# Row statistics of even batches one half later, row loads ahead of moves, and one load ahead of a subtraction, in a fused attention and experts kernel

## The chip, the cores and the metric

The kernel runs on one core of a Trainium2 chip, with five engines that each work through a queue of their own in order: TensorE (PE), VectorE (DVE), ScalarE (ACT), GpSimd (POOL) and SyncE (SP). They wait for one another by semaphores. The metric is the device time of one execution in microseconds.

## The reference

A block with a residual stream `x` of 16 batches of 128 tokens and 256 features. First cross attention: 16 heads of 64, keys and values from the context and from the batch itself, so 256 keys for 128 queries. Then a layer of experts: a shared one and the best of eight for each token.

```python
xn = layer_norm(ctx) * ln1_w + ln1_b
lat = (layer_norm(layernorm(x)) * ln2_w + ln2_b) * (1 + cond) + cond
q = lat @ Wq.T
k, v = split(concat(xn, lat) @ Wkv.T)
x = x + softmax(q k^T / 8) v @ Wo.T        # by head
x = x + experts(layernorm(x))              # shared expert, and the best of 8
```

All matrices are float32. The kernel splits each operand into a rounded high part and the rest (`_hi` and `_lo` in its names), and makes a product of three matmuls.

## The kernel before

The attention part takes one batch after the other; each batch has two halves of eight heads. Batch 0 to 2 and the first half of 3 are written out, then a loop of five rounds follows, and the end is written out again. A round is four halves, by their functions on VectorE: `odd_half_1(2i+3)`, `even_half_0(2i+4)`, `even_half_1(2i+4)`, `odd_half_0(2i+5)`. The order on each engine is written by hand, and every engine has functions of the same names.

In a half, TensorE makes the logits, then value products of the batch before, keys, queries and values. VectorE takes the row maxima (`row_max`, L1003); ScalarE the exponentials (`exps`, L768); VectorE the inverse sums (`inverse_sums`, L1010); ScalarE normalises (L777); VectorE transposes the probabilities (`transpose_blocks`, L1015); SP moves them to PT by twelve transfers (`move_probs`, L422), and POOL by four more (`keep_probs`, L555). The loop takes the queries of two batches together (`pair_unit` on TensorE, `pair_hi` on ScalarE, `pair_lo` on VectorE).

The inputs of batch n go this way, with one buffer at each step:

- SP loads its context and latents into RC and RX (`load_rows`, L392 and L393), when `norm_rows(n-1)` has read them;
- VectorE takes the statistics (`norm_stats`, L927 to L932); POOL makes the inverse deviation RS (`norms`, that is `rstd`, L530 and L532); VectorE normalises (`norm_rows`, L940 and L941) and transposes (`transpose_inputs`, L945);
- SP stores the result to `turned` (`store_inputs`, L408); POOL loads it back in another order into INT (`load_inputs`, four transfers, L371);
- VectorE scales it into KVF (`modulate`, L960 and L962); ScalarE makes the high part (`kv_hi`, L719; `next_hi`, L737, for the latents of the next pair) and POOL the low part by a subtraction (`kv_lo`, L537; in `odd_half_1` the QIN subtraction, L576).

The wait that ties TensorE to VectorE in `odd_half_1` stands in `pair_unit`: the unit 0 writes a bank that the first `o_lo` (L1020) reads, the unit 1 one that the second reads.

```python
if u == 1:
    pe.wait_ge(v_ol, 2 * e - 2)
```

`residual` (L1039) adds the projected output to the residual and takes its statistics (L1030, L1033); TensorE's value products of the next half wait for its sum.

Of the kernel before, what the change touches and what calls it, by code (L numbers as in the profile page):

```python
# [156 lines left out]
def attention_part(nc, a, mem):  # L157
# [4 lines left out]
    with ctx:  # L162
# [202 lines left out]
        def load_inputs(engine, n):  # L365
            engine.wait_ge(d_turned, 16 * n)
            if not isinstance(n, int) or n > 1:
                engine.wait_ge(v_kvf, n)
                engine.nop(nofuse=True)
            for j in range(4):  # L370
                engine.dma_start(INT[QUADS[j], :, :],  # L371
                                 turned[:, 128 * j:128 * (j + 1)].rearrange("(i a) f -> a i f", i=4))\
                      .then_inc(d_int1 if isinstance(n, int) and n == 1 else d_int, 16)
# [8 lines left out]
        def _(sp):  # L382
            def one(t, n):
                return t[n] if isinstance(n, int) else t[bass.ds(n, 1), :, :].rearrange("a p d -> (a p) d")

            def load_rows(n):
                if not isinstance(n, int) or n:
                    sp.wait_ge(v_xn1, n)

                ctx_n, x_n = (a["first"][i] if isinstance(n, int) and n == 0 else one(a[name], n)  # L390
                              for i, name in enumerate(("ctx", "x")))
                sp.dma_start(RC[:, :], ctx_n).then_inc(d_rows, 16)  # L392
                sp.dma_start(RX[:, :], x_n).then_inc(d_rows, 16)  # L393
# [11 lines left out]
            def store_inputs(n):  # L405

                sp.wait_ge(v_cxn, n)
                sp.dma_start(turned, CXN_ALL).then_inc(d_turned, 16)  # L408
# [15 lines left out]
            def batch(n, rows=True, first=False, second=False, last=False):  # L424
                if first:
                    store_inputs(1)
                if rows:
                    load_rows(n + 2)
                if first:
                    load_inputs(sp, 1)  # L430
                    load_late()
                move_probs(n, 0)
                if not first:
                    load_residual(n - 1)
                    if not second:
                        store_sum(n - 2)
                if rows:
                    store_inputs(n + 2)
                if not last:
                    move_probs(n, 1)  # L440

# [27 lines left out]
                    sp.dma_start(rows, ZERO).then_inc(d_zero, 16)  # L469

            def even_half_0(n):
                if isinstance(n, int):
                    load_rows(n + 2)
                load_rows(n + 3)
                store_inputs(n + 2)
                move_probs(n, 0)
# [38 lines left out]
        def _(pool):  # L515
# [11 lines left out]
            def rstd(lo, n, var_ready, ve_sem, done, count):  # L527

                pool.wait_ge(var_ready, count)
                pool.tensor_tensor(VE[:, lo:lo + n], MV[:, lo:lo + n, 1], EPST[:, 0:n], ALU.add).then_inc(ve_sem, 1)  # L530
                pool.wait_ge(ve_sem, count)
                pool.tensor_tensor(RS[:, lo:lo + n], VE[:, lo:lo + n], MHALF[:, 0:n], ALU.pow).then_inc(done, 1)  # L532

            def kv_lo(n, par):

                pool.wait_ge(a_kvh, n + 1)
                pool.tensor_tensor(KVL[par][:, :, :], KVF[par][:, :, :], KVH[par][:, :, :].bitcast(FP32),  # L537
                                   ALU.subtract).then_inc(p_kvl, 1)

            def norms(n):  # L540
                rstd(0, 2, v_mv, p_ve, p_rs, n + 1)
# [23 lines left out]

            def half_0(b, par):
                keep_probs(b - 1, 1)
                kv_lo(b + 1, 1 - par)
                if par == 1:
                    load_inputs(pool, b + 2)  # L570
                rstd(3, 1, v_mv3, p_ve3, p_rs3, b - 1)

            def odd_half_1(b, n):
                keep_probs(b, 0)
                pool.wait_ge(a_qin, n)
                pool.tensor_tensor(QIN[1][:, :, :], KVF[1][:, :, P:KEYS], QIN[0][:, :, :].bitcast(FP32),  # L576
                                   ALU.subtract).then_inc(p_qin, 1)
                norms(b + 3)

            def even_half_1(b):  # L580
                keep_probs(b, 0)
# [341 lines left out]
        def _(dve):  # L923
            def norm_stats(n):

                dve.wait_ge(d_rows, 32 * (n + 1))
                dve.bn_stats(ST[:, 0, :], RC[:, :])  # L927
                dve.bn_stats(ST[:, 1, :], RX[:, :]).then_inc(v_st, 1)
                dve.wait_ge(v_st, n + 1)
                dve.nop(nofuse=True)  # L930
                dve.bn_aggr(MV[:, 0, :], ST[:, 0, :])
                dve.bn_aggr(MV[:, 1, :], ST[:, 1, :]).then_inc(v_mv, 1)  # L932

            def norm_rows(n):
                dve.wait_ge(p_rs, n + 1)
                if isinstance(n, int) and n == 0:
                    cn, xn, rc, rx = CN_FIRST, XN_FIRST, RC[:, :], RX[:, :]
                else:
                    cn, xn, rc, rx = CN, XN, *(t[:, :].rearrange("p (j f) -> p j f", j=4) for t in (RC, RX))
                dve.tensor_scalar(cn, rc, MV[:, 0, 0:1], RS[:, 0:1], ALU.subtract, ALU.mult)  # L940
                dve.tensor_scalar(xn, rx, MV[:, 1, 0:1], RS[:, 1:2], ALU.subtract, ALU.mult).then_inc(v_xn1, 1)  # L941
# [63 lines left out]
            def inverse_sums(h, g):  # L1005
                dve.wait_ge(a_exp, HP * h + 2 * g + 2)
                if not early(h, 1):
                    dve.wait_ge(a_pr, HP * (h - 1) + 2 * g + 2)
                part = slice(2 * g, 2 * g + 2)
                dve.reciprocal(RINV[:, part, :], SUM[:, part, :]).then_inc(v_rinv, 1)  # L1010
# [24 lines left out]
            def residual(b):  # L1035

                dve.wait_ge(t_out, b + 1)
                sum_ready(b)
                dve.tensor_tensor(X2[:, :], PS[:, OB, 0:D], RR[:, :], ALU.add).then_inc(v_sum, 1)  # L1039
                sum_statistics(b)  # L1040
# [52 lines left out]
            def even_half_0(b):  # L1093
                h = 2 * b
                row_max(h, 0)
                if isinstance(b, int):
                    q_lo(h + 1, 1)
                row_max(h, 1)
                if not isinstance(b, int):
                    pair_lo(b, 2)  # L1100
                k_lo(h + 1, 1, 0)
                k_lo(h + 1, 1, 1)
                inverse_sums(h, 0)
                if isinstance(b, int):
                    norm_stats(b + 2)
                    modulate(b + 1, 1)
                norm_rows(b + 2)
                if not isinstance(b, int):
                    pair_lo(b, 3)
                inverse_sums(h, 1)  # L1110
                residual(b - 2)
                transpose_blocks(h, 0, 0)
                conditions(b + 2)
                transpose_inputs(b + 2)
                for p in (1, 2, 3):
                    transpose_blocks(h, 0, p)
# [18 lines left out]
            def odd_half_1(b):  # L1135
                h = 2 * b + 1
                row_max(h, 0)
                row_max(h, 1)
                modulate(b + 2, 1)
                o_lo(h - 3, 0)  # L1140
                norm_stats(b + 3)
                o_lo(h - 2, 1)
                expert_input(b - 2)
                k_lo(h + 1, 0, 0)
                inverse_sums(h, 0)
                k_lo(h + 1, 0, 1)
                inverse_sums(h, 1)
                pair_lo(b + 1, 0)
                transpose_blocks(h, 1, 0)
                pair_lo(b + 1, 1)  # L1150
                for p in (1, 2, 3):
                    transpose_blocks(h, 1, p)

            def even_half_1(b):
                h = 2 * b + 1
                row_max(h, 0)
                row_max(h, 1)
                o_lo(h - 3, 0)
                norm_stats(b + 3)
                o_lo(h - 2, 1)  # L1160
                expert_input(b - 2)
                k_lo(h + 1, 0, 0)
                inverse_sums(h, 0)
                k_lo(h + 1, 0, 1)
                dve.wait_ge(d_turned, 16 * (b + 2))
                norm_rows(b + 3)
                inverse_sums(h, 1)
                if isinstance(b, int):
                    q_lo(h + 1, 0)
                for p in (0, 1):  # L1170
                    transpose_blocks(h, 1, p)
                transpose_inputs(b + 3)
                for p in (2, 3):
                    transpose_blocks(h, 1, p)
# [1367 lines left out]
```

## Time and profile before

| | us |
|---|---|
| median of 3 runs | 726.97 (725.83 to 727.70) |
| profiled execution | 727.12 |
| its span | 725.3 |
| TensorE busy | 675.9 (93%) |
| VectorE busy | 474.7 (65%) |
| ScalarE busy | 433.5 (60%) |
| POOL busy | 282.8 (39%) |
| mean granted clock of TensorE | 0.974 |

The span runs from the first to the last instruction. Matmuls are pipelined and their ends are modelled, so a busy TensorE is not one at its peak. In the timeline a row has its start, its length, and in brackets how long the engine sat idle before it and what ended that. A wait for several semaphores is put down to the one that came last.

### The profile page before, as it was taken

Reading aid. Unit: us, or ns where it says so; the run is one execution under the profiler, and the core shown is the slowest. Engines: PE = TensorE matmul, PEld = TensorE weight load, DVE = VectorE, ACT = ScalarE, POOL = GpSimd, SP = SyncE. Lnnn points to the kernel's source line nnn. Section 1 sums busy time; section 2 is a strip of 40 time slices with the busy share of each in tenths; the row PEclk is TensorE's granted clock in tenths of the full one; section 3 lists DMA queues with packets and bytes.
Section 4 is the critical chain, followed back from the end, with each engine's and each line's share of the span. In section 5 each row is a group of like instructions: output and inputs, shape, how many; then the busy total and the mean of one; then the engine's idle time right before and its main releaser. Section 6 shows DMA issues by size and latency. Waiting matters only on the chain. (4 is left out here: it accounts for less than half of the span.)

```text
span 725.3 us, 17693 instructions
## 1 busy us (share of the span) xinstructions
PE 675.9 (93%) x5811; PEld 625.5 (86%) x5812; DVE 474.7 (65%) x972; ACT 433.5 (60%) x1175; POOL 282.8 (39%) x441
## 2 busy tenths in 40 slices
PE   8899796996996997899799999999999999999997
PEld 8789685986896896788689898888889999999997
DVE  7776784785785685787688775747645677454443
ACT  4887585785786768588588887544226355222222
POOL 2843623243234143134135664106631154433323
PEclk9999899998999899899999999999999999999999
DMA  7645433454354345245255453300476999888880
GB/s 276 172 127 145 117 107 99 107 157 116 101 148 127 87 126 145 78 132 149 80 130 153 121 146 90 114 24 1 125 210 191 281 349 317 259 273 259 255 262 7
DMA packets 77935, 111.75 MB, mean 154 GB/s; under 512 B 28732, under 2 KB 45758, under 8 KB 77632
## 3 DMA queue, kind: packets, MB, share of 16 engines
q1 hardware_dynamic: 66016, 92.73, 43.0%
q0 software_dynamic: 8864, 18.38, 9.1%
q8 instruction: 27, 0.44, 0.3%
q10 hardware_dynamic: 3008, 0.03, 0.3%
q14 instruction: 20, 0.16, 0.1%
HBM read 63.74 MB, written 16.67 MB: 111 GB/s over the span
## 5 line engine op out<-in xcount | busy, mean ns | idle before, releaser
L1286 PE MATMUL PS<-BIG 128*128 128x256 f32 (+1 forms) x1404 | 235.2, 325 | 36.1 <-DVE OTL L1020 24.5
L1286 PEld LDWEIGHTS PS<-BIG 128*128 128x128 f32 x1404 | 201.3, 198 | 57.9 <-DVE OTL L1020 31.4
L768 ACT ACTIVATE PR<-PS,NMX 128x256 f32<-128x256 f32 x256 | 119.4, 483 | 46.0 <-DVE NMX L1003 46.0
L777 ACT ACTIVATE PR<-PR,RINV 128x256 f32<-128x256 f32 x256 | 108.3, 518 | 35.8 <-DVE RINV L1010 35.8
L2430 PE MATMUL PS<-XST,W 128*128 128x128 f32 x1012 | 116.7, 275 | 0.0
L2430 PEld LDWEIGHTS PS<-XST,W 128*128 128x128 f32 x1012 | 115.0, 192 | 0.1
L555 POOL DMA_DIRECT2D PT<-PR x128 | 65.4, 516 | 105.3 <-DVE PR L1015 61.6
L1015 DVE STREAM_TRANSPOSE PR<-PR 128x512 f32<-128x512 f32 x124 | 83.5, 692 | 5.6 <-ACT PR L777 2.2
L1003 DVE TENSOR_REDUCE NMX<-PS 128x4 f32<-128x1024 f32 x64 | 75.0, 1204 | 3.7 <-PE PS L1365 3.6
L1396 PE MATMUL PS<-PT,V 128*64 128x128 f32 x1024 | 62.0, 281 | 5.0 <-DVE X L1039 5.0
L1396 PEld LDWEIGHTS PS<-PT,V 128*64 128x64 f32 x1024 | 57.9, 141 | 7.5 <-issue 5.6
L1899 POOL DMA_INDIRECT out_x<-YS,WHO x23 | 31.1, 1351 | 85.1 <-DVE YS L2280 70.0
L2347 PE MATMUL PS<-BIG 128*128 128x512 f32 x252 | 60.0, 393 | 0.3 <-DVE ROWS L2163 0.2
L1978 ACT ACTIVATE SIL<-PS 128x640 f32<-128x640 f32 x22 | 15.5, 706 | 74.8 <-PE PS L2430 74.8
L1365 PEld LDWEIGHTS PS<-BIG 64*128 64x128 f32 x768 | 47.5, 185 | 12.3 <-issue 10.8
L990 DVE TENSOR_TENSOR BIG<-PS,BIG 128x512 fp32r<-128x512 f32 x64 | 43.6, 685 | 21.9 <-ACT BIG L742 21.6
L2347 PEld LDWEIGHTS PS<-BIG 128*128 128x128 f32 x252 | 46.6, 188 | 10.8 <-DVE ROWS L2163 0.8
L768 ACT ACTIVATION_READ_ACCUMULATOR PR<-PS,NMX 128x1 f32 x256 | 55.1, 215 | 0.0
L1365 PE MATMUL PS<-BIG 64*128 64x256 f32 x768 | 54.1, 286 | 1.0 <-DVE BIG L978 1.0
L537 POOL TENSOR_TENSOR BIG<-KVF,BIG 128x512 fp32r<-128x512 f32 x15 | 19.3, 1289 | 90.4 <-ACT BIG L719 90.4
L2457 PE MATMUL PS<-BIG,MRH 128*128 x276 | 51.7, 288 | 0.6 <-DVE MRH L2255 0.6
L2237 DVE TENSOR_TENSOR ROWS<-PS,SIL 128x640 f32<-128x640 f32 x22 | 18.1, 824 | 50.1 <-ACT SIL L1979 50.0
(197 smaller groups left out, 1099.1 us busy)
## 6 DMA issues: line engine op xcount, KB each, us to landing
PT<-PR SPq DMA_DIRECT2D x368, 64.0 KB, 2.3
W<-in_w SPq DMA_DIRECT2D x29, 640.0 KB, 4.4
W<-in_w SPq DMA_DIRECT2D x21, 768.0 KB
PT<-PR POOLq DMA_DIRECT2D x128, 64.0 KB, 2.5
turned<-CXN SPq DMA_DIRECT2D x15, 256.0 KB, 2.0
INT<-turned POOLq DMA_DIRECT2D x56, 64.0 KB, 2.7
xs_sorted<-C SPq DMA_DIRECT2D x26, 128.5 KB, 3.0
W<-in_w SPq DMA_DIRECT2D x8, 352.0 KB, 3.6
```

Source lines behind the costliest of these rows:

```text
L555: pool.dma_start(PT[H][QUADS[j], i, :, :, :], PR[H][QUADS[i], j, :, :, :]).then_inc(d_own[H], 16)
L768: last = act.activation(probs, logits, ACT.Exp, bias=NMX[:, g, own, p % 2:p % 2 + 1], accum_out=SUM[:, p, own:own + 1])
L777: last = act.activation(probs, probs, ACT.Copy, scale=RINV[:, p, own:own + 1])
L990: dve.tensor_tensor(KL[:, part, :], twos(PROJ[1 + i]), KH[:, part, :].bitcast(FP32), ALU.subtract).then_inc(v_k, 1)
L1003: dve.tensor_reduce(NMX[:, g, :, :], src, AX.X, ALU.max, negate=True).then_inc(v_mx, 1)
L1015: dve.transpose(probs, probs).then_inc(v_tr, 1)
L1286: last = pe.matmul(dst, stat(s, k), mov(m, k), start=n == 0, stop=n == len(todo) - 1)
L1365: last = pe.matmul(twos(LG[p // 2][own])[:, p % 2, :], q[OWN[own], j, :], k[OWN[own], j, :], start=n == 0, stop=n == 2)
L1396: last = pe.matmul(PS[OWN[own], o_bank(h, H), P * p:P * (p + 1)], values(H, par)[:, t, e:e + DH], PT[H][:, :, t, 2 * p + own, :], start=t ...
L2347: last = pe.matmul(dst, stat(s, k), mov(m, k), start=n == 0, stop=n == len(todo) - 1)
L2430: last = pe.matmul(h[:, P * c:P * (c + 1)], lhs13(W13[par], k, c), XST[par][:, :, k, :], start=k == 0, stop=k == KD - 1)
L2457: last = pe.matmul(PS[:, EY[par], 0:D], mid[s][:, P * f:P * (f + 1)], w2(m, f), start=n == 0, stop=n == len(todo) - 1)
```

## The change

The statistics of an even batch's rows move from `odd_half_1` to `even_half_0` behind it, on VectorE and on POOL; there `norm_rows` stands behind the second `inverse_sums`. In `even_half_1` the statistics stand some instructions later. POOL makes `norms` of even batches behind `kv_lo`. SP asks for the rows of batch 4 at the end of batch 1 ahead of its moves, and not in `even_half_0(2)`. POOL loads the inputs of odd batches ahead of the `kv_lo` of the even batch in front. The first hunk is SP's `batch`, the second SP's `even_half_0`, the next two POOL's `half_0` and `odd_half_1`, the last three VectorE's.

```diff
--- before.py
+++ after.py
@@ -436,6 +436,8 @@
                         store_sum(n - 2)
                 if rows:
                     store_inputs(n + 2)
+                if second:
+                    load_rows(n + 3)
                 if not last:
                     move_probs(n, 1)
 
@@ -469,8 +471,6 @@
                     sp.dma_start(rows, ZERO).then_inc(d_zero, 16)
 
             def even_half_0(n):
-                if isinstance(n, int):
-                    load_rows(n + 2)
                 load_rows(n + 3)
                 store_inputs(n + 2)
                 move_probs(n, 0)
@@ -565,9 +565,11 @@
 
             def half_0(b, par):
                 keep_probs(b - 1, 1)
-                kv_lo(b + 1, 1 - par)
                 if par == 1:
                     load_inputs(pool, b + 2)
+                kv_lo(b + 1, 1 - par)
+                if par == 0:
+                    norms(b + 2)
                 rstd(3, 1, v_mv3, p_ve3, p_rs3, b - 1)
 
             def odd_half_1(b, n):
@@ -575,7 +577,6 @@
                 pool.wait_ge(a_qin, n)
                 pool.tensor_tensor(QIN[1][:, :, :], KVF[1][:, :, P:KEYS], QIN[0][:, :, :].bitcast(FP32),
                                    ALU.subtract).then_inc(p_qin, 1)
-                norms(b + 3)
 
             def even_half_1(b):
                 keep_probs(b, 0)
@@ -1101,13 +1102,13 @@
                 k_lo(h + 1, 1, 0)
                 k_lo(h + 1, 1, 1)
                 inverse_sums(h, 0)
+                norm_stats(b + 2)
                 if isinstance(b, int):
-                    norm_stats(b + 2)
                     modulate(b + 1, 1)
-                norm_rows(b + 2)
-                if not isinstance(b, int):
+                else:
                     pair_lo(b, 3)
                 inverse_sums(h, 1)
+                norm_rows(b + 2)
                 residual(b - 2)
                 transpose_blocks(h, 0, 0)
                 conditions(b + 2)
@@ -1138,7 +1139,6 @@
                 row_max(h, 1)
                 modulate(b + 2, 1)
                 o_lo(h - 3, 0)
-                norm_stats(b + 3)
                 o_lo(h - 2, 1)
                 expert_input(b - 2)
                 k_lo(h + 1, 0, 0)
@@ -1156,11 +1156,11 @@
                 row_max(h, 0)
                 row_max(h, 1)
                 o_lo(h - 3, 0)
-                norm_stats(b + 3)
                 o_lo(h - 2, 1)
                 expert_input(b - 2)
                 k_lo(h + 1, 0, 0)
                 inverse_sums(h, 0)
+                norm_stats(b + 3)
                 k_lo(h + 1, 0, 1)
                 dve.wait_ge(d_turned, 16 * (b + 2))
                 norm_rows(b + 3)
```

## Rows read from the trace of the kernel before

**Rows 1.** Waits of the whole span: waiting line, releaser, us in total, times, longest

```profile
DVE ST L927 <- DMA RX<-in_x: 35.8, 6, 6.9
PE PS L1286 <- DVE OTL L1020: 24.5, 5, 5.3
```

**Rows 2.** Timeline of VectorE in the loop: start us, us, engine, line, operation

```profile
106.19 2.31 DVE L1003 TENSOR_REDUCE NMX<-PS 128x4 f32<-128x1024 f32 x2
...
184.74 2.35 DVE L1003 TENSOR_REDUCE NMX<-PS 128x4 f32<-128x1024 f32 x2 [0.98 <-PE PS L1365]
...
191.23 0.39 DVE L940 TENSOR_SCALAR CXN<-RC,MV,RS 128x256 f32<-128x256 f32 x1
...
192.96 0.18 DVE L1010 RECIPROCAL RINV<-SUM 128x4 f32<-128x4 f32 x1 [0.31 <-ACT PR L768]
194.32 0.42 DVE L1039 TENSOR_TENSOR X<-PS,RR 128x256 f32<-128x256 f32 x1 [1.18 <-PE PS L1286]
...
198.75 2.31 DVE L1003 TENSOR_REDUCE NMX<-PS 128x4 f32<-128x1024 f32 x2
...
221.10 2.36 DVE L1003 TENSOR_REDUCE NMX<-PS 128x4 f32<-128x1024 f32 x2
224.66 0.34 DVE L960 TENSOR_SCALAR KVF<-INT,LNP 128x128 f32<-128x128 f32 x1 [1.20 <-DMA INT<-turned]
...
232.27 0.43 DVE L927 BATCH_NORM_STATS2 ST<-RC 128x6 f32<-128x256 f32 x1 [5.90 <-DMA RX<-in_x]
...
242.18 2.35 DVE L1003 TENSOR_REDUCE NMX<-PS 128x4 f32<-128x1024 f32 x2 [1.47 <-PE PS L1365]
...
392.89 2.32 DVE L1003 TENSOR_REDUCE NMX<-PS 128x4 f32<-128x1024 f32 x2
```

**Rows 3.** Timeline of TensorE in the same round

```profile
214.97 2.93 PE L1286 MATMUL PS<-BIG 128*128 128x512 f32 x12
...
227.16 1.68 PE L1286 MATMUL PS<-BIG 128*128 128x256 f32 x12 [1.07 <-POOL BIG L576]
234.00 7.23 PE L1286 MATMUL PS<-BIG 128*128 128x256 f32 x24 [5.17 <-DVE OTL L1020]
241.17 1.68 PE L1365 MATMUL PS<-BIG 64*128 64x256 f32 x24
```

**Rows 4.** A stretch: us, TensorE busy (instructions), granted clock, DMA share, GB/s

```profile
234.00:241.20 7.20, 7.20 (x26) 0.57 0.00 0
```

**Rows 5.** Timeline of SP's queue, the load of the even batch's latents

```profile
230.08 0.37 SPq L393 DMA_DIRECT2D RX<-in_x  x1
```

**Rows 6.** Timeline of POOL in the same round

```profile
195.03 1.30 POOL L537 TENSOR_TENSOR BIG<-KVF,BIG 128x512 fp32r<-128x512 f32 x1 [8.60 <-ACT BIG L719]
...
205.12 0.21 POOL L530 TENSOR_TENSOR VE<-MV,EPST 128x2 f32<-128x2 f32 x1
205.41 0.70 POOL L532 TENSOR_TENSOR RS<-VE,MHALF 128x2 f32<-128x2 f32 x1
...
220.16 2.21 POOL L371 DMA_DIRECT2D INT<-turned  x4
...
226.31 0.72 POOL L576 TENSOR_TENSOR BIG<-KVF,BIG 128x256 fp32r<-128x256 f32 x1 [0.60 <-ACT BIG L737]
```

**Rows 7.** Timeline of ScalarE in the same round

```profile
194.32 0.63 ACT L719 ACTIVATE BIG<-KVF 128x512 fp32r<-128x512 f32 x1
...
224.81 0.62 ACT L784 ACTIVATE OTH<-PS 128x512 fp32r<-128x512 f32 x1
```

**Rows 8.** Timeline of VectorE ahead of the loop

```profile
74.79 0.43 DVE L927 BATCH_NORM_STATS2 ST<-RC 128x6 f32<-128x256 f32 x1 [6.94 <-DMA RX<-in_x]
...
77.68 0.17 DVE L1010 RECIPROCAL RINV<-SUM 128x4 f32<-128x4 f32 x1
...
91.42 0.41 DVE L940 TENSOR_SCALAR CXN<-RC,MV,RS 128x256 f32<-128x256 f32 x1 [2.60 <-POOL RS L532]
```

**Rows 9.** Timeline of POOL ahead of the loop

```profile
64.71 2.21 POOL L371 DMA_DIRECT2D INT<-turned  x4
```

## The prediction

> **What bounds the kernel now.** I read the page first, then the list of waits, then the timeline of each engine over one round of the attention loop, and last the granted clock by stretches. The chain that ended last runs back only through the second part (routing and experts), where TensorE never waits long; nothing of the change lies there, so all it can do is let that part start earlier. In the list of waits the reader is to see two entries that belong together: VectorE waits for a row transfer six times, 35.8 us in all, and TensorE waits for VectorE's OTL five times, 24.5 us [rows 1].
>
> One round of the loop has four halves, which I call A (odd batch, second half), B (even batch, first half), C (even, second) and D (odd, first); each begins for VectorE with its two row maxima. In the round that I follow, A is 221.10 to 242.18 (21.08), B 184.74 to 198.75 (14.01), C and D together 198.75 to 221.10 (22.35) [rows 2]. Five rounds run from 106.19 to 392.89, 286.70 us. In A, VectorE reaches `norm_stats`, which waits 5.90 for RX; the second `o_lo`, behind it in the same queue, is late; so TensorE's `pair_unit(1)` waits 5.17, and its 24 matmuls then take 7.23 [rows 3]. The granted clock of that stretch is 0.57 [rows 4], near the lower of the two levels (1.2 of 2.4 GHz). At the full clock 12 such matmuls take 1.68 and the 12 of the value units 2.93 [rows 3], 4.6 together: the stall costs 2.6 more behind itself. The row is late because SP asks for RX at 230.08, behind twelve moves [rows 5], and the data are there 2.2 later.
>
> **Half A after the change.** Times count from A's first row maximum (221.10). Two things leave VectorE's queue: the wait for rows with its statistics (two reads and two aggregates, about 1.0), and probably the wait of 1.20 for INT [rows 2]. INT was issued by POOL from 220.16 to 222.37 [rows 6], and VectorE could begin at 224.66, 2.3 after the last. POOL now issues it ahead of the subtraction of 1.3, as soon as D's `modulate` has read the buffer, some 3.4 earlier: it lands about 2 ahead of its reader. The subtraction moves back by up to 2.2 in exchange, but it waits for ScalarE's `kv_hi`, which comes 1.5 behind that `modulate`, so it loses only about 0.1, and TensorE needs it in A, over 2 later. What sets A then is ScalarE: its second `o_hi` ends at 225.43 [rows 7], 4.33 into A; `next_hi` 0.42, POOL's QIN subtraction 0.72 [rows 6] and the hand-overs bring `pair_unit(0)` to about 5.6 (6.06 now). Two pair units and the value units follow without a stop, 1.68 + 1.68 + 2.93, the logits start at about 11.7, and VectorE follows 1.01 behind as now (241.17 to 242.18). A: 12.7, a gain of 8.4. The first round's A has a POOL queue with one more weight split in it; its QIN subtraction ends 1.3 later: 14.0.
>
> **Half B: where the wait goes.** `norm_stats` stands in B behind `inverse_sums(h, 0)`, about 19 after A began; the rows land 11 after A began, so no wait for DMA is left, with 8 in hand. Its 1.0 fits ahead of `inverse_sums(h, 1)`, which today waits for exponentials until 192.96, 8.22 into B [rows 2]. But `norm_rows` needs POOL's `norms`, and POOL has these now behind `kv_lo`. `kv_lo` waits for ScalarE's `kv_hi`, which ends at 194.95 [rows 7], 10.21 into B; `kv_lo` is 195.03 to 196.33 [rows 6], so `norms` begin at 11.6. They last 0.99, from the first operation's start at 205.12 to the second's end at 206.11 [rows 6], so RS is there at 12.55. VectorE, free at 8.4, stands still to 12.65: a new wait of 4.25. Behind it in its queue are `residual`, the four probability transposes, the input transpose and the row maxima of C. `norm_rows` (two operations like the 0.39 at 191.23) take 0.75, so the residual sum starts at 13.4 where it started at 9.58 (194.32). From there to C's row maxima it is 4.43 as now (194.32 to 198.75): B is 17.8, a loss of 3.8. TensorE waits for the residual sum ahead of C's value products; by 13.9 it is there, 0.3 late.
>
> Nothing in front of the wait can be moved by the change: today `norms` of this batch were done in A. POOL's `rstd` of the sum and SP's move of PT come 4 later too; their readers lie a whole half on. What is late next is C's row maxima. With them goes ScalarE, which has nothing to do until they come, and so the exponentials. C and D are chains from row maximum to exponentials to transposes, with TensorE ahead of them, so I expect none of the 3.8 back.
>
> **Halves C and D.** C's `norm_stats` moves behind `inverse_sums(h, 0)`. POOL's moves and four INT issues end about 4.9 into C, ahead of the new statistics, and RS comes about 8.1 into C, where `norm_rows` begins at 7.6 today: 0.15 lost, 22.5 for C and D.
>
> **Ahead of the loop.** The integer `even_half_0(2)` has the longest wait of all: 6.94 to 74.79, for row 4 [rows 8]. SP now asks for it before the moves of batch 1, some 10 us earlier, for about 0.9 of SP's time in which it would have waited anyway. The next limit is `modulate(3)`: INT is issued until 66.92 [rows 9] and by the 2.3 of A lands at about 69.4. Four operations of 0.26 to 0.34 apart bring `inverse_sums(h, 1)` to 70.7 instead of 77.68, 7.0 earlier; `norm_rows` now stands behind it. The next known limit, POOL's chain up to the RS for which VectorE waits at 91.42 [rows 8], hangs on the normalisation behind that reciprocal and moves by the same 7.0.
>
> **The sum.** The loop: 14.0 + 4 x 12.7 + 5 x (17.8 + 22.5) = 266.3 against 286.7, a gain of 20.4. With the 7.0 ahead of it: 27.4. The profiled execution took 727.12 with a span of 725.3, so 699.7; the median of the three runs is 726.97, 0.15 below, so 699.6. What follows the loop is the same order with the same distances and simply starts earlier.
>
> **What is not shown.** The wait in B does not exist before. From below its price is nothing: it would take idle time in C and D to give back all 3.8. From above it is 3.8, plus a loss of clock as in A, 2.6. I take 3.8, because VectorE's row maxima of D and A start now right behind its own transposes, not behind TensorE. TensorE's remaining pauses I work out at 0.3 to 1.3 each; the pauses of 5 us lead to 0.57 [rows 4]. I take the full clock.
>
> The Trainium skill, "TensorE: Matmul & The Clock Gate", Part 1, says that the slow clock is the default state and activity releases it, so that a waiting array comes back slow. The trace agrees for the pause of 5.17. Read strictly, that rule counts the new short pauses too: by it the sum would go towards the 712.7 of the first rival below, by the rows it stays at 699.6.
>
> **The rivals.**
> First, the clock: the shorter round keeps several small pauses of TensorE in B, C and D, and the clock falls in each round after all. Its price by A's row is at most 2.6 a round, 13 in all: 712.7, or 706 if half of it shows. For it: the clock has fallen behind such waits. Against it: every pause is a quarter of the one that did it. Chance 0.13.
> Second, the wait in B is partly given back: C is TensorE's from its value products on, and the delay of VectorE shrinks there. Half of 19 back makes 690, all of it 681. Against it: D's row maxima follow VectorE's transposes without a pause. Chance 0.14.
> Third, the other side: POOL reaches `norms` late in B, for VectorE's wait there is as long as POOL is late. With 27.4 to lose over five rounds it decides from an RS that comes 5.5 later than my 12.55, at 18 into B, for instance if the four PT issues ahead of `kv_lo` block. They end 8 before `kv_hi` now, so it needs that much delay first: about 730. Chance 0.03.
> Fourth, the change does not do what it says: the rows are late in B as well, because SP's moves push them. They would have to land 8 later than they do. Then A gains and B loses the same: about 727. Chance 0.03.
>
> **How the numbers follow.** Likeliest, 0.67: 699.6, its own range 695 to 704 (0.8 up or down in each round's A and B). The first two rivals hold 0.27 on its two sides; with 692 to 708 I take in the nearer half of each, and leave out under 0.2. About 0.3% (2.2 us) is what a measurement can tell from no change. Faster by more than that: the likeliest, the first two rivals, 0.94; within it 0.03; slower 0.03.
>
> **What would show it.** Right: no wait of `norm_stats` for RX in the loop nor at 67.9; one of 4 to 4.5 of VectorE's L940 for POOL's RS in each B; A some 12.7 and B 17.8 long, a round near 53; no wait of TensorE over 2 us in the loop and a granted clock of 1.00 from there to the end; no wait for INT in A. Wrong: RS in B long before 12.5 or long after it, a wait of TensorE for something that the halves above do not name, C or D shorter or longer than 22.5 together, or a granted clock below 0.95 in the loop.

## The result and the profile after

| | before | after |
|---|---|---|
| median of 4 runs each, same chip | 727.34 (725.83 to 729.15) | 694.10 (693.62 to 694.63) |
| profiled execution | 727.12 | 693.62 |
| its span | 725.3 | 691.9 |
| five rounds of the loop | 286.70 | 261.62 |
| mean granted clock of TensorE | 0.974 | 0.999 |

The ratio is 0.9542 (95%: 0.9519 to 0.9566): faster. The prediction had 699.6, with a range of 692 to 708.

VectorE's lines count one higher after the change (L1003 is L1004, L927 is L928, L940 is L941, L1039 is L1040). The timeline of VectorE, from the loop's first row maxima over one round to its end, answers to [rows 2]:

```profile
97.84 2.32 DVE L1004 TENSOR_REDUCE NMX<-PS 128x4 f32<-128x1024 f32 x2
...
151.14 2.36 DVE L1004 TENSOR_REDUCE NMX<-PS 128x4 f32<-128x1024 f32 x2
153.41 0.34 DVE L961 TENSOR_SCALAR KVF<-INT,LNP 128x128 f32<-128x128 f32 x1
...
163.51 2.36 DVE L1004 TENSOR_REDUCE NMX<-PS 128x4 f32<-128x1024 f32 x2
...
169.98 0.40 DVE L928 BATCH_NORM_STATS2 ST<-RC 128x6 f32<-128x256 f32 x1
...
176.05 0.41 DVE L941 TENSOR_SCALAR CXN<-RC,MV,RS 128x256 f32<-128x256 f32 x1 [4.17 <-POOL RS L532]
...
176.70 0.42 DVE L1040 TENSOR_TENSOR X<-PS,RR 128x256 f32<-128x256 f32 x1
...
180.94 2.32 DVE L1004 TENSOR_REDUCE NMX<-PS 128x4 f32<-128x1024 f32 x2
...
188.97 0.41 DVE L941 TENSOR_SCALAR CXN<-RC,MV,RS 128x256 f32<-128x256 f32 x1 [0.60 <-POOL RS L532]
...
192.68 2.32 DVE L1004 TENSOR_REDUCE NMX<-PS 128x4 f32<-128x1024 f32 x2
...
203.16 2.36 DVE L1004 TENSOR_REDUCE NMX<-PS 128x4 f32<-128x1024 f32 x2
...
359.46 2.31 DVE L1004 TENSOR_REDUCE NMX<-PS 128x4 f32<-128x1024 f32 x2
```

The halves are the differences of the starts of the row maxima: A 12.37 (151.14 to 163.51), B 17.43, C 11.74, D 10.48. The 5.90 for RX and the 1.20 for INT are gone from A; in B stands a new wait of 4.17 for POOL's RS. From the loop's end (the row maxima at 359.46) to the last instruction it is 332.44 (691.9 less 359.46), as before (725.3 less 392.89, 332.41). So all of the 33.4 by which the span is shorter lies at or ahead of 359.46.

Where the new wait comes from is seen on POOL [rows 6]:

```profile
173.78 1.29 POOL L537 TENSOR_TENSOR BIG<-KVF,BIG 128x512 fp32r<-128x512 f32 x1 [7.60 <-ACT BIG L720]
175.03 0.20 POOL L530 TENSOR_TENSOR VE<-MV,EPST 128x2 f32<-128x2 f32 x1
175.30 0.71 POOL L532 TENSOR_TENSOR RS<-VE,MHALF 128x2 f32<-128x2 f32 x1
```

POOL stands idle for 7.60 at `kv_lo`, with `norms` queued behind it; their input had been there since VectorE's statistics (169.98 and the three short operations behind it, done by 171.1). On TensorE the same round, to be held against [rows 3]:

```profile
156.70 5.86 PE L1286 MATMUL PS<-BIG 128*128 128x256 f32 x36 [0.80 <-POOL BIG L578]
162.49 1.69 PE L1365 MATMUL PS<-BIG 64*128 64x256 f32 x24
...
177.26 3.72 PE L1396 MATMUL PS<-PT,V 128*64 128x128 f32 x64
...
184.45 3.04 PE L1286 MATMUL PS<-BIG 128*128 128x512 f32 x12 [0.53 <-DVE OTL L1021]
188.50 1.68 PE L1365 MATMUL PS<-BIG 64*128 64x256 f32 x24 [1.01 <-DVE BIG L991]
```

The pause of 5.17 in A has gone; the longest one left in this round is 1.01, and it lies in C (1.04 in the whole loop, in A). The view by stretches, one row for each of A, B, C and D (length, then the busy time and instruction count of TensorE, its weight loads, VectorE, ScalarE and POOL, the granted clock, the DMA share, GB/s):

```profile
151.14:163.51 12.37, 11.57 (x108) 10.42 (x106) 10.81 (x21) 11.22 (x34) 3.21 (x6) 1.00 0.51 135
163.51:180.94 17.43, 17.42 (x185) 16.16 (x181) 10.92 (x26) 10.82 (x32) 4.87 (x9) 1.00 0.37 105
180.94:192.68 11.74, 10.20 (x83) 8.93 (x83) 9.88 (x21) 9.97 (x30) 5.12 (x10) 1.00 0.50 140
192.68:203.16 10.48, 10.08 (x104) 8.85 (x105) 8.73 (x20) 9.10 (x29) 5.73 (x11) 1.00 0.62 163
```

The clock is 1.00 throughout, where it was 0.57 behind the pause [rows 4]. The second row deserves a look: VectorE waits 4.17 in B, but TensorE is busy for 17.42 of 17.43. It goes ahead into the value products that belong to C (185 matmuls in B and 83 in C, where the kernel before has 128 and 133), and its idle time falls into C, 1.54, when it has used up its lead.

### The profile page after: what moved, and what is told of

It is laid out like the page before. It is cut to its first block and busy times, and to the rows that moved or that the text cites. A ratio compares the mean times of both kernels' runs of the same rounds, so it can differ in the third digit from the quotient of the medians.

```text
span 691.9 us, 17693 instructions
## 1 busy us (share of the span) xinstructions
PE 664.1 (96%) x5811; PEld 612.2 (88%) x5812; DVE 475.0 (69%) x972; ACT 431.6 (62%) x1175; POOL 281.1 (41%) x441
## 5 line engine op out<-in xcount | busy, mean ns | idle before, releaser
L1286 PE MATMUL PS<-BIG 128*128 128x256 f32 (+1 forms) x1404 | 224.8, 315 | 13.0 <-DVE BIG L991 4.3
L1286 PEld LDWEIGHTS PS<-BIG 128*128 128x128 f32 x1404 | 190.7, 188 | 35.4 <-DVE OTL L1021 9.2
L1004 DVE TENSOR_REDUCE NMX<-PS 128x4 f32<-128x1024 f32 x64 | 75.1, 1206 | 0.1
L1396 PE MATMUL PS<-PT,V 128*64 128x128 f32 x1024 | 59.9, 274 | 0.3
L1396 PEld LDWEIGHTS PS<-PT,V 128*64 128x64 f32 x1024 | 55.7, 137 | 3.1 <-issue 1.8
L769 ACT ACTIVATION_READ_ACCUMULATOR PR<-PS,NMX 128x1 f32 x256 | 56.9, 222 | 0.0
L2347 PEld LDWEIGHTS PS<-BIG 128*128 128x128 f32 x252 | 46.6, 188 | 10.9 <-DVE ROWS L2163 0.9
L743 ACT ACTIVATE BIG<-PS 128x512 fp32r<-128x512 f32 x64 | 39.5, 616 | 8.7 <-PE PS L1286 8.7
```

The lines of the kernel that those rows point to most:

```text
L769: last = act.activation(probs, logits, ACT.Exp, bias=NMX[:, g, own, p % 2:p % 2 + 1], accum_out=SUM[:, p, own:own + 1])
L1004: dve.tensor_reduce(NMX[:, g, :, :], src, AX.X, ALU.max, negate=True).then_inc(v_mx, 1)
L1286: last = pe.matmul(dst, stat(s, k), mov(m, k), start=n == 0, stop=n == len(todo) - 1)
L1396: last = pe.matmul(PS[OWN[own], o_bank(h, H), P * p:P * (p + 1)], values(H, par)[:, t, e:e + DH], PT[H][:, :, t, 2 * p + own, :], start=t ...
L2347: last = pe.matmul(dst, stat(s, k), mov(m, k), start=n == 0, stop=n == len(todo) - 1)
```

## The experiments

Each kernel ran in a profile and three further rounds; the ratio is that to the kernel before on the same chip.

| kernel | us | ratio (95%) | A | B | C | loop |
|---|---|---|---|---|---|---|
| after | 694.10 | 0.9542 (0.9519 to 0.9566) | 12.37 | 17.43 | 11.74 | 261.62 |
| e1_norms_first | 682.00 | 0.9387 (0.9361 to 0.9414) | 12.44 | 14.00 | 12.24 | 247.98 |
| e2_inputs_behind | 700.65 | 0.9617 (0.9587 to 0.9647) | 12.81 | 17.43 | 11.75 | 267.47 |
| e3_pool_late | 702.37 | 0.9638 (0.9609 to 0.9668) | 12.38 | 18.81 | 11.75 | 268.53 |
| e4_rows_early | 697.34 | 0.9596 (0.9567 to 0.9624) | 14.47 | 14.00 | 11.88 | 256.11 |
| e5_prologue | 721.59 | 0.9917 (0.9893 to 0.9941) | 20.67 | 14.00 | 11.88 | 288.64 |
| e6_stats_between | 693.23 | 0.9540 (0.9510 to 0.9569) | 12.37 | 17.45 | 10.97 | 258.47 |
| e7_rows_ahead | 695.94 | 0.9546 (0.9517 to 0.9576) | 12.37 | 17.52 | 11.75 | 262.03 |
| e8_first_between | 679.69 | 0.9335 (0.9308 to 0.9362) | 12.40 | 13.99 | 11.89 | 246.31 |
| e9_early_ahead | 680.58 | 0.9358 (0.9327 to 0.9389) | 12.41 | 14.01 | 11.87 | 246.31 |
| e10_kept_busy | 718.04 | 0.9858 (0.9827 to 0.9889) | 18.41 | 13.85 | 11.88 | 276.35 |

A, B and C are those of the second round; D is 10.5 in all of them. The first A is longer in every kernel, and so is the third C: 13.3 in the kernel before and in those without the long wait in B, 11.9 in the others.

### The wait in B

**e1_norms_first**: the kernel after, with POOL's `norms` ahead of `kv_lo`.

```diff
-                kv_lo(b + 1, 1 - par)
                 if par == 0:
                     norms(b + 2)
+                kv_lo(b + 1, 1 - par)
```

> The changed kernel with one order turned round: in the even batches' first half POOL makes the inverse deviations of the next rows ahead of the subtraction kv_lo, not behind it. Theory (the new wait in half B costs its full length, 3.6 us a round, because VectorE is late for the row maxima of C): VectorE's wait for RS in B goes from 4.2 to under 0.5 us and B from 17.4 to about 14; TensorE's own work, some 49.5 us a round, then bounds the round of 52.3, so about 2.8 us a round are left to gain, 14 in all: 680. If VectorE's saving counted in full: 676. Rival (the wait is hidden by slack in C and D): 693 to 695.

The wait that was 4.17 in VectorE's timeline is 0.27:

```profile
161.10 2.36 DVE L1004 TENSOR_REDUCE NMX<-PS 128x4 f32<-128x1024 f32 x2
...
169.76 0.41 DVE L941 TENSOR_SCALAR CXN<-RC,MV,RS 128x256 f32<-128x256 f32 x1 [0.27 <-POOL RS L532]
...
175.10 2.31 DVE L1004 TENSOR_REDUCE NMX<-PS 128x4 f32<-128x1024 f32 x2
```

B falls from 17.43 to 14.00, C rises from 11.74 to 12.24, and the loop is 13.6 shorter. So the place of two small POOL operations in their queue cost some 12 us of the time (694.10 to 682.00; 680 was expected).

**e3_pool_late**: the other direction. POOL makes the subtraction of the even half a second time ahead of `norms`, with the same result. Shown is the part in `kv_lo`; only the loop's even half passes `again`.

```diff
                 pool.wait_ge(a_kvh, n + 1)
+                if again is not None:
+                    pool.tensor_tensor(KVL[par][:, :, :], KVF[par][:, :, :], KVH[par][:, :, :].bitcast(FP32),
+                                       ALU.subtract).then_inc(p_again, 1)
+                    pool.wait_ge(p_again, again)
                 pool.tensor_tensor(KVL[par][:, :, :], KVF[par][:, :, :], KVH[par][:, :, :].bitcast(FP32),
                                    ALU.subtract).then_inc(p_kvl, 1)
```

> The changed kernel with the subtraction kv_lo of half B made twice (the second writes the same values again), so POOL comes to the inverse deviations some 1.35 us later in B. Theory (VectorE waits in B as long as POOL is late and nothing behind takes it up): the wait for RS in B goes from 4.2 to 5.5 us, B from 17.4 to 18.8, the time to 700.5, 6.5 more. Rival (slack in C and D takes part of it): 694 to 697.

VectorE's timeline (VectorE's lines count five higher here):

```profile
167.28 2.36 DVE L1009 TENSOR_REDUCE NMX<-PS 128x4 f32<-128x1024 f32 x2
...
181.20 0.41 DVE L946 TENSOR_SCALAR CXN<-RC,MV,RS 128x256 f32<-128x256 f32 x1 [5.54 <-POOL RS L533]
...
186.09 2.31 DVE L1009 TENSOR_REDUCE NMX<-PS 128x4 f32<-128x1024 f32 x2
```

The wait grows by 1.37, B by 1.38 and the loop by 6.91, five times 1.38. So the 1.37 by which POOL is later cost 1.38 in every round. The other way it is less: e1 makes the wait 3.90 shorter, and the loop 2.73 a round.

**e7_rows_ahead**: the kernel after, with B's `norm_rows` ahead of the second `inverse_sums`, its order before the change.

```diff
-                inverse_sums(h, 1)
                 norm_rows(b + 2)
+                inverse_sums(h, 1)
```

> The changed kernel with norm_rows of the even half back ahead of the second inverse_sums, so that the new wait for RS also holds up the reciprocals on which ScalarE's last two normalisations hang. Theory (in half B nothing but the row maxima of C sets the time, and the late normalisations fit behind VectorE's first transposes): B stays 17.4 to 17.8, the time 694 to 696. Rival (ScalarE's normalisations and the copies of values behind them become late for TensorE): B 18.5 or more, 699 or over.

B is 17.52, the loop 0.4 longer, and the ratio the same within the intervals. This part of the change does next to nothing, since everything behind the wait is late in either order.

### Half A

**e2_inputs_behind**: the kernel after, with INT loaded behind `kv_lo` again.

```diff
+                kv_lo(b + 1, 1 - par)
                 if par == 1:
                     load_inputs(pool, b + 2)
-                kv_lo(b + 1, 1 - par)
```

> The changed kernel with POOL's load of the odd batch's inputs back behind the subtraction kv_lo. Theory (the load ahead takes the wait for INT out of half A): modulate in A waits 0.5 to 1.2 us for INT again, pair_unit(0) starts some 0.5 later, and 2 in the first round: about 698, 3 to 4 more than the changed kernel. Rival (TensorE's start in A hangs on ScalarE's copies alone and the load was hidden): 694.

The loop is 5.85 longer: the later rounds lose 0.44 to 0.52 in A, where VectorE waits 1.14 to 1.19 for INT, but the first A loses 3.95 (17.57 against 13.62). TensorE's timeline and its clock in that half:

```profile
107.97 7.39 PE L1286 MATMUL PS<-BIG 128*128 128x256 f32 x36 [2.32 <-POOL BIG L578]
```

```profile
107.97:115.28 7.31, 7.31 (x36) 6.48 (x36) 4.35 (x7) 5.31 (x16) 0.00 (x0) 0.77 0.36 103
```

The 36 matmuls took 5.86 at the full clock in the kernel after, so 1.5 of the loss is clock, behind a pause of 2.32. The expectation had no clock loss there, and missed by that.

**e4_rows_early**: the kernel before, with only SP's order in the loop changed, so that the rows come early and the statistics stay in A.

```diff
-            move_probs(3, 0)
             with sp.Fori(0, LOOPS - 1) as i:
-                half_1(2 * i + 3, rows=True)
+                load_rows(2 * i + 6)
+                move_probs(2 * i + 3, 0)
+                half_1(2 * i + 3)
                 even_half_0(2 * i + 4)
                 half_1(2 * i + 4, inputs=True)
-                move_probs(2 * i + 5, 0)
+            move_probs(NB - 3, 0)
```

> The kernel before with one order changed in the loop: SP asks for the even batch's rows ahead of the moves at the end of half D, not behind them. The statistics stay where they were, in half A. Theory (the wait of norm_stats for a transfer that stood behind twelve moves cost TensorE its 5 us and its clock): no wait for RX in the loop, A about 13, B stays 14.0, a round of about 50 and a loop 32 us shorter: about 694, with nothing moved. Rival (moving the statistics was needed, as the rows cannot come earlier): A stays at 20 to 21 and the time at 727.

The wait for RX is gone and the loop is 256.11, shorter than after the change, without any statistics being moved. But A is 13.4 to 15.4 behind the first round, not 12.4, so the time stays some 3 above the expectation. One reason is the wait for INT, 1.7 to 2.8 where it was 1.1 to 1.7; VectorE and TensorE in the second A:

```profile
162.56 0.35 DVE L961 TENSOR_SCALAR KVF<-INT,LNP 128x128 f32<-128x128 f32 x1 [2.77 <-DMA INT<-turned]
```

```profile
165.06 5.90 PE L1287 MATMUL PS<-BIG 128*128 128x256 f32 x36 [2.66 <-POOL BIG L577]
```

Here a pause of 2.66 is followed by matmuls at the length that they have after the change (5.90 and 5.86). The longest A, 15.35 in the third round, has another reason. There the wait for INT is 2.10 and TensorE's pause only 1.97, but the same 36 matmuls take 7.42, at a mean granted clock of 0.77:

```profile
215.24 7.42 PE L1287 MATMUL PS<-BIG 128*128 128x256 f32 x36 [1.97 <-POOL BIG L577]
```

```profile
215.24:222.66 7.42, 7.42 (x38) 6.62 (x38) 5.81 (x13) 6.01 (x18) 0.90 (x2) 0.77 0.21 62
```

**e10_kept_busy**: the kernel before, with 36 matmuls that nobody reads put into TensorE's pause, so that the stall stays and the activity around it changes.

```diff
                 if u == 1:
+                    pe.wait_ge(a_exp, HP * (2 * e))
+                    for _ in range(36):
+                        pe.matmul(PS[:, LG[0][0], 0:KEYS], WQS[0][:, 0, 0, 0:128], WQS[0][:, 0, 1, 0:KEYS],
+                                  start=True, stop=True)
                     pe.wait_ge(v_ol, 2 * e - 2)
```

> The kernel before with TensorE kept busy while it waits in half A: 36 matmuls more, some 4.2 us, into a logits bank that nobody reads any more, ahead of the wait for the second OTL; they compute nothing that is used. The wait of VectorE for the rows stays. Theory (the lower clock behind the wait costs 2.6 us of its own a round, and they lie on the path): the granted clock behind the wait is 0.95 or more, the 24 matmuls take 4.6 and not 7.2, A is 18.5 to 19.5 and the time 7 to 12 lower: 715 to 720. Rival (behind the wait VectorE and ScalarE set A's end, the clock costs nothing): 725 to 728.

VectorE still waits for RX, 6.37 in the third A. TensorE has 4.57 more of work in that A, and what follows takes 4.46, not 7.23; its timeline and its clock:

```profile
224.22 4.57 PE L1316 MATMUL PS<-BIG 128*128 128x256 f32 x36 [0.23 <-ACT PR L768]
229.62 4.46 PE L1286 MATMUL PS<-BIG 128*128 128x256 f32 x24 [0.83 <-DVE OTL L1020]
```

```profile
229.62:234.01 4.39, 4.39 (x24) 1.00 0.00 0
```

The loop is 10.35 shorter, 2.07 a round, with the stall untouched. That is what the clock behind the stall cost. The rows of the kernel before agree: behind the five pauses of 4.21 to 5.33 the 24 matmuls took 5.77, 6.72, 7.23, 6.90 and 5.74, together 10.1 more than five times 4.46. The round that the prediction followed had the largest loss.

### Ahead of the loop, and C

**e5_prologue**: the kernel before, with only the rows of batch 4 asked for ahead of batch 1's moves.

```diff
                     store_inputs(n + 2)
+                if second:
+                    load_rows(n + 3)
...
-                if isinstance(n, int):
-                    load_rows(n + 2)
                 load_rows(n + 3)
```

> The kernel before with only the request for the rows of batch 4 moved ahead of the moves of batch 1. Theory: the wait of 6.9 us ahead of the loop goes, 7.2 us in all: 720. Rival (the loop's start is set by POOL's chain, the gain is lost there): 725 to 727.

The loop starts at 100.01 instead of 106.19, 6.18 earlier; in the profiled execution 1.9 of it goes again in the loop, whose halves A vary between 19.6 and 21.6 in the kernel before. The median of the runs is 5.8 lower (727.37 and 721.59; 720 was expected), under 1%, but outside the noise.

**e6_stats_between**: the kernel after, with C's statistics back between the two `o_lo`.

```diff
                 o_lo(h - 3, 0)
+                norm_stats(b + 3)
                 o_lo(h - 2, 1)
...
                 inverse_sums(h, 0)
-                norm_stats(b + 3)
```

> The changed kernel with the statistics in half C back between the two OTL subtractions, where VectorE now waits 0.71 us for ScalarE. Theory (C is VectorE's and POOL's chain): the wait of 0.60 for RS in C goes, C is 11.0 to 11.3 long and not 11.74, 2 to 3.5 us in all: 691 to 692. Rival (C's end is set by ScalarE or TensorE): 694.

VectorE's wait for RS in C (0.60 after) is gone, C is 10.97 in four rounds, and the loop is 3.15 shorter. The median is 0.9 lower than that of the kernel after, and the intervals of the ratios overlap. The profile separates the two, the time does not.

### Two versions that are faster than both

**e8_first_between** joins e1 and e6 on the kernel after. **e9_early_ahead** starts from the kernel before and moves no statistics: the SP edits of e4 and e5, and INT loaded ahead of `kv_lo`, as here:

```diff
-                kv_lo(b + 1, 1 - par)
                 if par == 1:
                     load_inputs(pool, b + 2)
+                kv_lo(b + 1, 1 - par)
```

> The changed kernel with both orders turned: inverse deviations ahead of kv_lo in half B (as in the run with norms first, 682.0), and the statistics of half C between the OTL subtractions. Theory (with norms first the round of 49.2 us is TensorE's own work): C's wait for RS goes but the round stays within 0.3 of 49.2: 681 to 682. Rival (VectorE's queue still sets C): C 0.7 us shorter, 678 to 679.

> The kernel before with no statistics moved: SP asks for the rows of batch 4 and, in the loop, of the even batches ahead of the moves, and POOL loads the odd inputs ahead of kv_lo. Theory (what A lost was the late transfer, not the place of the statistics): no wait for RX or INT in A, A 12.4 to 13, B 14.0, C 11.9, D 10.5, a round of 49 to 50 bound by TensorE: about 682, 12 under the changed kernel. Rival (the statistics in A still hold up the second OTL subtraction there): A 14 or more, 690 or over.

Both loops are 246.31 long, and the times are the same within their intervals. For e8 a round within 0.3 of 49.2 was expected; it is 48.75, with C 0.35 shorter than in e1, so the place of C's statistics still cost that much there. One round of e8, by halves:

```profile
148.40:160.80 12.40, 12.01 (x114) 10.63 (x112) 10.84 (x21) 11.25 (x34) 3.22 (x6) 1.00 0.50 141
160.80:174.79 13.99, 13.99 (x127) 12.94 (x125) 11.18 (x25) 10.79 (x32) 4.88 (x9) 1.00 0.46 131
174.79:186.68 11.89, 11.89 (x133) 10.81 (x130) 10.22 (x22) 9.85 (x30) 5.16 (x10) 1.00 0.50 139
186.68:197.15 10.47, 10.47 (x105) 9.55 (x106) 8.73 (x21) 9.21 (x30) 5.74 (x11) 1.00 0.62 162
```

TensorE is busy for 48.36 of the 48.75. By this view the order of the other engines can win 0.39 of such a round at most; that a busy TensorE could itself be faster is not ruled out. The whole loop in the same view, of the kernel before, the kernel after, e8 and e10, one after the other:

```profile
106.19:392.89 286.70, 254.39 (x2356) 230.91 (x2354) 202.56 (x411) 208.28 (x617) 99.66 (x180) 0.95 0.44 119
```

```profile
97.84:359.46 261.62, 247.69 (x2366) 222.90 (x2364) 203.12 (x412) 206.62 (x617) 98.12 (x180) 1.00 0.48 131
```

```profile
98.34:344.65 246.31, 243.16 (x2356) 221.67 (x2354) 205.64 (x411) 206.60 (x617) 98.42 (x180) 1.00 0.51 140
```

```profile
105.59:381.94 276.35, 266.77 (x2536) 243.67 (x2534) 201.13 (x412) 207.09 (x617) 99.39 (x180) 1.00 0.45 124
```

TensorE's idle time in the loop is 32.3 before, 13.9 after and 3.2 in e8 (length less busy time). The change took away 18.4 of idle time and 6.7 of busy time. That is not the split between stall and clock: e10 puts the clock at about 10, and after the change TensorE's busy time is 4.5 above that of e8, for the same work and at the same clock, which the views do not explain. Of the 15.3 between the loops after and of e8, 13.6 are the wait in B (e1).

## Why the prediction was right, and where its sizes were off

The main mechanism was the one forecast: the wait for the row leaves A, TensorE's pause and its slow matmuls go with it, and a wait for RS appears in B. The time came out 5.5 below the forecast, inside the range and outside the likeliest case's own 695 to 704 by 0.9. The step that failed is "I expect none of the 3.8 back", under C and D below; the other misses are of size, all to the same side, so that none hides another. By its steps (shorter than forecast is minus):

| step | forecast | measured | in the sum |
|---|---|---|---|
| ahead of the loop | 7.0 earlier | 7.19 earlier by the change | -0.19 |
| first A | 14.0 | 13.62 | -0.38 |
| four A | 12.7 | 12.38 in the mean | -1.28 |
| five B | 17.8 | 17.44 in the mean | -1.82 |
| five C and D | 22.5 | 22.26 in the mean | -1.20 |
| row maxima ahead of the first changed instruction | where they were | 1.16 earlier | -1.16 |

The last column adds to -6.03: 4.68 in the loop (266.3 forecast, 261.62 measured) and 1.35 at its start (99.19 and 97.84). The profiled execution is 6.1 below the 699.7 forecast for it, and the median of the runs 5.5 below its 699.6.

**A.** Forecast were about 5.6 to `pair_unit(0)`, then pair and value units, logits at about 11.7, and 1.01 to the row maxima. Measured: 5.56 (156.70 less 151.14), 5.79 to the logits (162.49), 1.02. The mis-sized term is the middle one. The three rows of 1.68, 1.68 and 2.93 add to 6.29, which put the logits at 11.9 and not at the 11.7 written. As one uninterrupted run the 36 matmuls took 5.86, since the length of a row reaches beyond the start of the row behind it. The INT wait is gone from every A but the first, where it is 0.34. Undoing that part alone (e2) gives it back.

**B.** RS came at 12.50 into B (forecast 12.55), and VectorE waited 4.17 (4.25). Behind it `norm_rows` took 0.65, not 0.75, and from the residual sum to C's row maxima it was 4.24, not 4.43. The loss of B was forecast at 3.8; against the 14.00 of e1, where only POOL's order differs, it is 3.43, and e3 shows that a longer wait goes into B one to one.

**C and D.** RS came at 7.92 into C (forecast 8.1), and VectorE, which waited 0.60 for it, went on at 8.03. The step that failed is "I expect none of the 3.8 back". C was forecast to lose 0.15 against the kernel before, where it is 11.88 in four rounds of five. The later statistics cost it 0.36 (12.24 in e1), but C came out at 11.74, so 0.50 of the 3.43 comes back there. TensorE, which the forecast had simply ahead, made 58 matmuls more in B (185 against 127 in e8), so C has that much less of its work left. ScalarE's first copy for the keys in C shows it: in e1 it waits for TensorE, after the change it does not.

```profile
180.04 0.60 ACT L743 ACTIVATE BIG<-PS 128x512 fp32r<-128x512 f32 x1 [0.81 <-PE PS L1286]
```

In the third round more comes back, 1.37 (13.28 in e1, 11.91 after). There POOL stands for 2.07 between two INT issues, VectorE waits 1.90 for RS in the kernel before, and C is 13.27; after the change the same gap makes the wait 0.76 and not 0.60. In the five rounds 3.4 of 17.2 come back, a fifth. The 22.35 from which the forecast started was that of one round; the mean of the five is 22.63. Two signs that the prediction gave for being wrong came: C and D are shorter than 22.5, and TensorE waits in C, 0.53 for OTL and 1.01 for BIG, which its halves do not name.

**Ahead of the loop.** The row maxima at 60.82 stand ahead of the first changed instruction, and start at 61.98 in the kernel before; over the ten experiments the same start lies between 60.93 and 62.99, so 1.16 is what two executions differ by, and no gain of the change. VectorE's timeline behind it answers to [rows 8]:

```profile
66.61 0.40 DVE L928 BATCH_NORM_STATS2 ST<-RC 128x6 f32<-128x256 f32 x1
...
68.16 0.35 DVE L961 TENSOR_SCALAR KVF<-INT,LNP 128x128 f32<-128x128 f32 x1 [0.48 <-issue]
...
69.20 0.17 DVE L1011 RECIPROCAL RINV<-SUM 128x4 f32<-128x4 f32 x1
...
83.07 0.41 DVE L941 TENSOR_SCALAR CXN<-RC,MV,RS 128x256 f32<-128x256 f32 x1 [1.55 <-POOL RS L532]
```

The 6.94 is gone. The next limit was forecast to be INT at 69.4 (66.92 and 2.3 add to 69.2); `modulate` already starts at 68.16, 1.24 ahead of that, which is the 1.16 and little else. At the next one, RS, VectorE still waits 1.55.

**The rivals.** The clock did not fall: 1.00 over the loop, with pauses up to 1.04. Its price for the first rival, 2.6 a round, came from the round with the largest loss; e10 has 2.07 in the mean. The second rival, that part of the wait in B comes back, is right in its mechanism and wrong in its size: a fifth, where it had half. It was given 0.14. With D at 10.48 nothing came back there. POOL's lateness does decide the time as the third rival said (e3), but POOL was not later than forecast (12.50 and 12.55). The rows were not late in B: no wait for RX stands there.

## What to carry to other kernels

When a wait on an in-order queue is taken away by moving its reader, look at what feeds the reader now: two POOL operations of 0.9 together, left behind a subtraction that waits for another engine, cost 12 us of 694. Asking for the data earlier and leaving the reader in its place (e9, 680.58) gave more than moving the reader did (694.10), and as much as moving it with its feeder put right (e8, 679.69). And price a TensorE stall with what follows it: in the kernel before, a stall of about 5 us in each round cost some 2 us more through the clock behind it. Last, follow a new wait over several stages: here VectorE's wait in B left TensorE busy there, and TensorE's idle time came in C.

## What the runs showed of the hardware

Of the 25.1 us that the loop became shorter, about 10 are the clock (e10: 10.35, with the stall in place). In e10, matmuls whose result is not used kept the granted clock at 1.00, the upper of the two levels (2.4 GHz), where it had been 0.57 behind an idle stretch. The Trainium skill, "TensorE: Matmul & The Clock Gate", Part 1, has it that the slow clock is the default and that activity releases it; e10 agrees, with 4.46 against 7.23 for the same 24 matmuls.

The length of the pause alone does not tell whether the clock falls: behind 5.17 the next stretch was granted 0.57 [rows 4], behind 2.32 it was 0.77 (e2). In e4, at one and the same place of the loop, it was 0.77 behind 1.97, while behind 2.66 the 36 matmuls took 5.90, as long as at 1.00. In the kernel before the longest of the five pauses, 5.33, has the smallest loss behind it (5.74 against 4.46). What else decides it, these runs leave open.

INT lands later in e4, where the rows are asked for beside it. POOL starts the four INT issues 0.97 ahead of A's row maxima in e4 (156.47 and 157.44) and 0.94 ahead in the kernel before (220.16 [rows 6], 221.10), and VectorE reaches `modulate` at the same 2.35 into A; the wait is 2.77 and not 1.20. The view of DMA issues over the 8 us around it (count, size of one, median us from issue to landing), first of the kernel before in its third round, then of e4 in its second:

```profile
PT<-PR SPq DMA_DIRECT2D x10, 64.0 KB, 2.3
INT<-turned POOLq DMA_DIRECT2D x4, 64.0 KB, 2.7
```

```profile
PT<-PR SPq DMA_DIRECT2D x8, 64.0 KB, 3.5
INT<-turned POOLq DMA_DIRECT2D x4, 64.0 KB, 3.8
RC<-in_ctx SPq DMA_DIRECT2D x1, 128.0 KB, 3.5
RX<-in_x SPq DMA_DIRECT2D x1, 128.0 KB, 4.3
```

Taken round by round from the second to the fifth, the difference is smaller: INT takes 3.2, 2.7, 2.7 and 2.5 in the kernel before and 3.8, 3.7, 3.3 and 3.5 in e4, so 0.6 to 1.0 longer, and VectorE's wait is 0.6 to 1.1 longer. That the two row loads are the cause is argued from this edit alone; SP's moves, too, start later in e4. With INT issued ahead of `kv_lo` (e9) the same row loads cost A nothing: it is 12.41.
